# A twelve-tile ring for the transposed weights, value products in four parts, and a new order within a step of the attention stage

**Trace summary.** One profiled execution on the slowest core, in us unless ns is written; L12 is line 12 of the kernel. 1 busy time (PEld: TensorE's weight loads), 2 busy tenths in 40 slices (PEclk: granted clock), 3 DMA queues, 4 the chain that ended last, 5 costly groups with the idle time before them and its releaser, 6 DMA issues. The chain is left out here.

```text
span 3846.8 us, 73715 instructions
## 1 busy us (share of the span) xinstructions
PE 3321.4 (86%) x22950; PEld 2130.6 (55%) x22950; DVE 2837.3 (74%) x6369; ACT 2571.3 (67%) x5953; POOL 2356.1 (61%) x6025
## 2 busy tenths in 40 slices
PE   7999999995888898878898757889988888888798
PEld 4444454443555566655655645555665555566466
DVE  6777767764788888578888867888885688886354
ACT  3444445544778888677889747888886678898221
POOL 2666666664766667576666547766666666666232
PEclk9999999996899999789999968999997799999899
DMA  3222222225555553355565234556534455641110
GB/s 126 87 104 88 88 93 99 93 82 168 144 157 163 169 154 84 112 152 161 168 175 136 65 87 141 161 168 178 138 88 116 132 165 163 172 123 42 54 33 28
DMA packets 363390, 467.03 MB, mean 121 GB/s; under 512 B 29461, under 2 KB 295061, under 8 KB 362521
## 3 DMA queue, kind: packets, MB, share of 16 engines
q1 hardware_dynamic: 362904, 461.54, 40.9%
HBM read 227.09 MB, written 234.36 MB: 120 GB/s over the span
## 5 line engine op out<-in xcount | busy, mean ns | idle before, releaser
L1081 ACT ACTIVATE junk<-D,nt 128x252 int8<-128x252 f32 (+57 forms) x1440 | 1069.3, 744 | 87.4 <-POOL nt L1172 65.2
L994 PE MATMUL banks<-kr,E 128*128 128x128 f32 (+1 forms) x4672 | 718.8, 303 | 145.2 <-issue 64.9
L994 PEld LDWEIGHTS banks<-kr,E 128*128 128x128 f32 (+1 forms) x4672 | 612.3, 205 | 280.2 <-issue 236.7
L967 PE MATMUL banks<-Sg,kpre 128*128 128x109 f32 (+51 forms) x1568 | 638.1, 506 | 26.3 <-POOL maskb L1236 13.6
L1104 ACT ACTIVATE AT<-banks 128x512 f32<-128x512 f32 (+3 forms) x768 | 347.0, 480 | 372.0 <-PE banks L994 210.0
L953 PE MATMUL banks<-kT,qT 64*128 64x343 f32 (+11 forms) x880 | 403.1, 541 | 166.7 <-DVE Sn L1310 157.5
L1335 DVE SCALAR_TENSOR_TENSOR W<-SG,sgn,W 128x76 f32<-128x76 int8 (+14 forms) x480 | 427.1, 929 | 126.7 <-POOL W L1191 124.9
L1310 DVE COPY Sn<-banks 128x686 f32<-128x686 f32 (+11 forms) x440 | 373.8, 849 | 182.7 <-PE banks L954 174.9
L585 DVE RECIPROCAL a_share<-a_share 128x512 f32<-128x512 f32 x128 | 419.9, 3324 | 70.3 <-POOL a_share L529 36.7
L1014 PE MATMUL banks<-AT,V 128*64 128x64 f32 x9216 | 379.8, 237 | 88.9 <-issue 72.7
L1081 ACT ACTIVATE SG<-D,nt 128x76 int8<-128x76 f32 (+14 forms) x480 | 356.6, 746 | 107.9 <-DVE hit L1350 107.3
(11 more groups left out here) (197 smaller groups left out, 5636.3 us busy)
## 6 DMA issues: line engine op xcount, KB each, us to landing
score_scratch<-Sn SPq DMA_DIRECT2D x96, 343.0 KB, 3.3
q_scratch<-a_share SPq DMA_DIRECT2D x32, 512.0 KB, 2.8
v_scratch<-a_share SPq DMA_DIRECT2D x32, 512.0 KB, 3.7
k_scratch<-a_share SPq DMA_DIRECT2D x32, 512.0 KB, 2.7
gate_scratch<-a_share SPq DMA_DIRECT2D x32, 512.0 KB, 2.8
kT<-k_scratch SPq DMA_DIRECT2D x32, 512.0 KB, 4.7
gateT<-gate_scratch SPq DMA_DIRECT2D x32, 512.0 KB, 11.9
qT<-q_scratch SPq DMA_DIRECT2D x31, 512.0 KB, 6.3
```

The costliest lines, as they stand in the source:

```text
L967: out = nc.tensor.matmul(bank[:, 0:c], kpre[:].rearrange("p h r -> p (h r)"), Sg[:, g % 3, c0:c1], start=True, stop=not diagonal)
L994: out = nc.tensor.matmul(ps[5 + i % 2][0:rows, c % 4 * P:(c % 4 + 1) * P], E[:, g % 4, c * P:c * P + rows], kr[:, g % 4, :], start=True, s ...
L1081: nc.scalar.activation(out, D[:, e, 1:1 + n], ACT.Sign, bias=nt[:, r, e:e + 1], scale=-1.0, accum_out=cnt[:, r, e:e + 1]).then_inc(s[f"cnt ...
```

**Old kernel.**

- median of 3 executions: 3849.13 us (3848.22 to 3856.22)
- profiled execution, its own time: 3848.61 us
- span of its profile: 3846.8 us
- TensorE busy: 3321.4 us (86%)
- VectorE busy: 2837.3 us (74%)
- ScalarE busy: 2571.3 us (67%)
- GpSimd busy: 2356.1 us (61%)
- mean granted TensorE clock: 0.924 of full speed

**Reference program.**

```python
# x: (B=4, n=1024, 256), H=16 heads of 64, 4 memory keys, TOPK=64
q, k, v = heads(x @ Wq), heads(x @ Wk), heads(x @ Wv)
k, v = concat(mem_k, k), concat(mem_v, v)
dots = einsum('bhid,bhjd->bhij', l2norm(q), l2norm(k)) * 10
dots = einsum('hg,bgij->bhij', W_pre_th, dots)          # mix over heads
dots = where(causal, mask_value, dots)
vk = top_k(dots, 64)[0][..., -1:]                       # 64th largest of a row
attn = softmax(where(dots < vk, mask_value, dots))
attn = einsum('hg,bgij->bhij', W_post_th, attn)         # mix over heads again
out = einsum('bhij,bhjd->bhid', attn, v) * head_scale
out = out * sigmoid(x @ Wg + bg)
x = x + out @ Wo
```

**Patch.**

`AT` becomes a ring of twelve tiles (96 rows instead of 64), so that the copies of the first four tiles of a half wait for the products of the half before the last one, and those of the last four for the half before. A half that wraps round the end of the ring is read in two pieces of 32 rows by one matmul, and its result is multiplied with the gates in two operations. The products come in four parts instead of two: part 0 in step 8+4hb, parts 1 and 2 in the next step, part 3 in the one after; the multiplication with the gates and the projection move one step later, to other places in the step. All four engines get other orders. The last line, a smaller reserve for descriptors of transfers, leaves the memory that the ring takes.

```diff
+RING = 12
+PARTS = 4
+def wraps(hb):
+    return 8 * hb % RING > RING - 8
...
+    UT = [0]
+    for hb in range(2 * NB):
+        UT.append(UT[-1] + (2 if wraps(hb) else 1))
...
-        AT = sb("AT", [P, IB, H, P // 2])
+        AT = sb("AT", [P, IB, H, RING * R8])
...
@@ values(hb, part_), TensorE @@
-                        pe.wait_ge(s["ut"], hb)
-                for p in range(4 * part_, 4 * part_ + 4):
+                        pe.wait_ge(s["ut"], UT[hb])
+                half, first = RING * R8 // 3, 8 * hb % RING * R8
+                last = half if wraps(hb) else 2 * half
+                for p in range(part_ * HP // PARTS, (part_ + 1) * HP // PARTS):
...
-                            out = nc.tensor.matmul(ps[7][lo:lo + DH, p * DH:(p + 1) * DH],
-                                                   V[:, c, h * DH:(h + 1) * DH], AT[:, c, h, :], start=(c == 0),
+                            into = ps[7][lo:lo + DH, p * DH:(p + 1) * DH]
+                            if not wraps(hb):
+                                rows = AT[:, c, h, first:first + 2 * half]
+                            else:
+                                into = into.rearrange("p (g n) -> p g n", g=2)
+                                rows = AT[:, c, h, :].rearrange("p (g n) -> p g n", g=3)[:, 0:3:2, :]
+                            out = nc.tensor.matmul(into, V[:, c, h * DH:(h + 1) * DH], rows, start=(c == 0),
...
@@ TensorE, step k @@
-                held = (k - 5) % 4 == 0
-                if k >= 9 and (k - 9) % 4 == 0 and (k - 9) // 4 < 2 * NB:
-                    values((k - 9) // 4, 1)
                 if k < S:
                     mix(2 * k, k - 3)
+                if k >= 9 and (k - 9) % 4 == 0 and (k - 9) // 4 < 2 * NB:
+                    values((k - 9) // 4, 1)
                 units(G, slots[0])
...
-                if k >= 14 and (k - 14) % 8 == 0 and (k - 14) // 8 < NB:
-                    project((k - 14) // 8)
                 units(G, slots[1])
+                if k >= 10 and (k - 10) % 4 == 0 and (k - 10) // 4 < 2 * NB:
+                    values((k - 10) // 4, 3)
+                if k >= 9 and (k - 9) % 4 == 0 and (k - 9) // 4 < 2 * NB:
+                    values((k - 9) // 4, 2)
                 if k >= 8 and (k - 8) % 4 == 0 and (k - 8) // 4 < 2 * NB:
                     values((k - 8) // 4, 0)
                 units(G, slots[2])
+                if k >= 15 and (k - 15) % 8 == 0 and (k - 15) // 8 < NB:
+                    project((k - 15) // 8)
...
@@ turned(g), ScalarE @@
-                if t == 0 and hb >= 1:
-                    act.wait_ge(s["av"], hb)
+                if t % 4 == 0 and hb + t // 4 >= 2:
+                    act.wait_ge(s["av"], hb - 1 + t // 4)
...
-                        out = nc.scalar.activation(AT[:, c0:c0 + c, :, t * R8:(t + 1) * R8],
+                        out = nc.scalar.activation(AT[:, c0:c0 + c, :, g % RING * R8:(g % RING + 1) * R8],
...
@@ ScalarE, step k @@
-                held = (k - 5) % 4 == 0
-                if 0 <= k - 5 < S and not held:
-                    turned(2 * (k - 5))
                 if searched(k - 2):
                     count(2 * (k - 2), 3)
                     count(2 * (k - 2) + 1, 3)
-                if searched(k - 1):
-                    count(2 * (k - 1) + 1, 1)
-                if 0 <= k - 5 < S and held:
+                if 0 <= k - 5 < S:
                     turned(2 * (k - 5))
                 if searched(k - 1):
                     count(2 * (k - 1), 1)
+                    count(2 * (k - 1) + 1, 1)
+                if 0 <= k - 3 < S:
+                    exps(2 * (k - 3))
                 if 0 <= k - 5 < S:
                     turned(2 * (k - 5) + 1)
                 if 0 <= k - 3 < S:
-                    exps(2 * (k - 3))
                     exps(2 * (k - 3) + 1)
...
@@ GpSimd, step k @@
+                if searched(k - 1):
+                    better(k - 1, 1)
                 if 0 <= k - 3 < S and 2 * (k - 3) % (IB * TPB) < 4:
                     cleared(k - 3)
-                if searched(k - 1):
-                    better(k - 1, 1)
...
+                if searched(k - 2):
+                    distance(k - 2)
                 if 0 <= k - 4 < S:
                     spread(2 * (k - 4))
-                if searched(k - 2):
-                    distance(k - 2)
+                if searched(k - 1):
+                    based(k - 1, 2)
                 if 0 <= k - 4 < S:
                     spread(2 * (k - 4) + 1)
                 if searched(k):
                     first(k)
-                if searched(k - 1):
-                    based(k - 1, 2)
-                if searched(k):
                     first_base(k)
...
@@ gated(hb), VectorE @@
+                made = ps[7][:].rearrange("p (c r) -> p c r", c=HP)
+                if wraps(hb):
+                    for i in range(2):
+                        rows = slice(o + i * P // 4, o + (i + 1) * P // 4)
+                        nc.vector.tensor_tensor(gT[:, :, rows], made[:, :, (1 - i) * P // 4:(2 - i) * P // 4],
+                                                gT[:, :, rows], ALU.mult).then_inc(s["ut"], 1)
...
@@ VectorE, step k @@
-                if k >= 9 and (k - 9) % 4 == 0 and (k - 9) // 4 < 2 * NB:
-                    gated((k - 9) // 4)
-                if k % 8 == 7 and k // 8 + 2 < NB:
-                    key_mean(k // 8 + 2)
                 if k < S:
                     take(2 * k, k - 3)
                 scored(G, slots[0])
+                if k % 8 == 7 and k // 8 + 2 < NB:
+                    key_mean(k // 8 + 2)
...
                     closest(2 * (k - 2) + 1)
+                    picked(k - 2)
                 scored(G, slots[2])
+                if 0 <= k - 3 < S:
+                    found = verdict(k - 3) if searched(k - 3) else None
+                    threshold(k - 3, found)
+                    select(2 * (k - 3))
+                if k >= 10 and (k - 10) % 4 == 0 and (k - 10) // 4 < 2 * NB:
+                    gated((k - 10) // 4)
                 if k >= 15 and (k - 15) % 8 == 0 and (k - 15) // 8 < NB:
                     residual((k - 15) // 8)
-                if 0 <= k - 3 < S:
-                    found = verdict(k - 3) if searched(k - 3) else None
-                if searched(k - 2):
-                    picked(k - 2)
-                if 0 <= k - 3 < S:
-                    threshold(k - 3, found)
-                    select(2 * (k - 3))
...
-    nc = bacc.Bacc("TRN2", target_bir_lowering=False, num_devices=1)
+    nc = bacc.Bacc("TRN2", target_bir_lowering=False, num_devices=1, dynamic_dma_scratch_size=256)
```

More of the change, by code:

```diff
@@ L1019, in values @@
                                 lo = DH * (h % 2)
-                                out = nc.tensor.matmul(ps[7][lo:lo + DH, (p + 1) * DH - R8:(p + 1) * DH],
+                                out = nc.tensor.matmul(ps[7][lo:lo + DH, p * DH + last - R8:p * DH + last],
                                                        V[0:MEM, ib + 1, h * DH:(h + 1) * DH], ATt[:, h, :],
                                                        start=False, stop=(ib == 0))
-                if part_ == 1:
+                if part_ == PARTS - 1:
                     out.then_inc(s["av"], 1)
             def project(G):
-                pe.wait_ge(s["ut"], 2 * (G + 1))
+                pe.wait_ge(s["ut"], UT[2 * (G + 1)])
                 for p in range(HP):
@@ L1040, in _ @@
                     slots = unit_slots(G)[4 * (k % 8):4 * (k % 8) + 4]
+                if k < S:
+                    mix(2 * k, k - 3)
                 if k >= 9 and (k - 9) % 4 == 0 and (k - 9) // 4 < 2 * NB:
                     values((k - 9) // 4, 1)
-                if k < S:
-                    mix(2 * k, k - 3)
                 units(G, slots[0])
-                if 0 <= k - 5 < S and held:
-                    post(2 * (k - 5) + 1)
-                if 0 <= k - 5 < S and not held:
+                if 0 <= k - 5 < S:
                     post(2 * (k - 5) + 1)
@@ L1410, in gated @@
                 dve.wait_ge(s["g_in"], 16 * (G + 1))
-                nc.vector.tensor_tensor(gT[:, :, o:o + P // 2], ps[7][:].rearrange("p (c r) -> p c r", c=HP),
-                                        gT[:, :, o:o + P // 2], ALU.mult).then_inc(s["ut"], 1)
+                made = ps[7][:].rearrange("p (c r) -> p c r", c=HP)
[4 more added lines that the diff above has]
+                                                gT[:, :, rows], ALU.mult).then_inc(s["ut"], 1)
+                else:
+                    nc.vector.tensor_tensor(gT[:, :, o:o + P // 2], made, gT[:, :, o:o + P // 2],
+                                            ALU.mult).then_inc(s["ut"], 1)
             def residual(G):
```

**Effect.** Run time went down by 3.1%.

The changed kernel takes 3727.98 us (median of 4, 3718.58 to 3744.58) against 3852.68 us for the kernel before in the same comparison (median of 4); the ratio is 0.9692, 95% interval 0.9658 to 0.9726. That is 119 us less (0.0308 x 3852.68). The profiled execution took 3744.58 us, the slowest of the four, so its trace shows some 17 us less of the gain than the medians do.

What follows compares the result with a forecast made beforehand. No engine saturated: three near it in wide blocks, the chain between engines setting the step in narrow ones. Gain 106 us less 21 us is 85 us; 3849 - 85 = 3764 us, predicted as 3765 us, range 3695 to 3840 us.

Steps and rivals of the forecast that it cites:

- removed waits: Half-block ends: ScalarE's 156.8 us and VectorE's 106.3 us of waits for value products nearly vanish; about 106 us counted as gained.
- a fifth: Share of the 106 us given back, 21 us, for products staying on TensorE and ScalarE's 205.3 us turned-weights wait possibly growing.
- The products were taken to stay as they were on TensorE: Wide blocks: the value products stay on TensorE, which has only 37 of 300 us idle; a reason for giving back a fifth.
- The added costs: Gate multiplication: 0.69 us each; every third half wraps and needs two shorter ones instead; the added cost was called small.
- The other orders: The other moves within the step were counted as neutral, with no time gained or lost.
- this danger: New orders make ScalarE or TensorE wait once more per step: 0.5 us in 256 steps, 128 us, near 3892 us; slower 0.13.

**Why the time fell, and where the prediction was right and wrong.**

The forecast was 3765 us, in a range of 3695 to 3840 us; measured are 3727.98 us against 3852.68 us, so direction and range held, with 119 us gained where 85 us were forecast.

**The main cause is how TensorE's value products are laid over the steps, not the release of a buffer.** Before, half of a half block's products stood in one piece in each of two successive steps, some 4.9 us a piece in the widest blocks, and everything that the other engines needed next from TensorE came behind them. With the ring, the products in quarters over three steps, and the multiplication with the gates and the projection a step later, but with none of the new orders on ScalarE and GpSimd, the kernel took 3721 us against 3842 us (ratio 0.9681, interval 0.9644 to 0.9717), which is all of the gain. With all of this kept, and only the products in halves over two steps, it took 3855 us against 3840 us, no gain. Of the 3.4% between these two, spreading over three steps with one long piece gave 2.2%, and four short pieces in two steps 1.0%. The second step of the products shows it most: 14.7 us before, 13.0 us after, in the wide blocks. The granted clock can be a part of this, as its mean over the profiled execution was 0.924 before and 0.929 after, and how large a part was not separated. It is not the whole: a wide block at a clock of 0.97 in both took 106.02 us before and 102.93 us after, with TensorE busy for 95.62 and 95.76 us.

**The step that failed: removed waits were counted as time gained.** The prediction said that ScalarE's 156.8 us of waits for the products and VectorE's 106.3 us at the gates would vanish and that what both engines lose, 106 us, would come back less a fifth; the fifth was to cover, among others, that ScalarE's wait for turned weights could grow. They did vanish, to nothing and to 1.3 us. But with the ring alone, ScalarE's stop gone, the kernel took 3837 us against 3842 us: its wait for turned weights rose from 205.3 to 366.5 us, the whole of what had left and not a fifth, since TensorE ran those turnings behind the same products. And with VectorE's stop at the gates taken away too, by moving the gates a step later and the second half of the products behind the first mixing of scores in the step, it took 3855 us against 3840 us; VectorE then waited 238.0 us for score units, the pieces of the next block's scores, 169.5 us before. Both waits were names for one thing, TensorE being late in two steps out of four (before, in the wide blocks, these two took 13.1 and 14.7 us, the others 11.8 and 12.0 us). That the sum came near is luck: the two waits that it was made of, taken away by themselves, gave nothing.

**The products were taken to stay as they were on TensorE.** The prediction used them as a reason to give back a fifth. Their time did stay (a product matmul has a median of 222 ns in both traces), but their places were what gained, a term that the sum did not have.

**The added costs were rightly small.** Wrapped halves cost 0.83 us in two multiplications in place of 0.69 us, 3 us in all, and their matmuls take as long as the others (median 222 ns each). The smaller reserve for descriptors was in the kernel with the ring alone too, and changed nothing there.

**The other orders were counted as neutral.** With ring and quarters in place that is right: 0.9681 without them and 0.9692 with them, intervals that overlap nearly whole. By themselves they cost 32 us (ratio 1.0083). The prediction named this danger, one more wait of ScalarE or TensorE in every step, but at 128 us. Which wait it is stays open. Without the ring ScalarE's wait for the products at the copy of turned weights was 305.8 us instead of 145.7 us; but with the ring that wait is gone, and with the products in halves and the gates early the orders still cost 30 us (ratio 1.0078). So it is the new places of products and gates that take the cost away, and not the ring.

**What the ring is for.** Alone it is worth nothing, and with halves over two steps the kernel took 3853 us without it and 3855 us with it. But in the loop's order the last quarter stands in the step after ScalarE's first copy of the next half. In one buffer of 64 rows that copy waits for the last quarter, and TensorE's turnings, which stand ahead of that quarter, wait for the copy, so neither could go on. So the spread over three steps needs the ring; this is read from the program, and the spread without a ring was not tried.

The Trainium skill, "Perfetto Trace Analysis", section "Optimization Strategy", says of the same gap repeating on the engine that should be saturated that it "can mean there isn't enough SBUF/PSUM for the next tile to be allocated". The gap of ScalarE at the end of each half looked like that, and here the measurement says otherwise: half as much buffer again, alone, has a ratio of 0.9993 (0.9966 to 1.002). The same section advises to find what blocks the engine and how to make that start sooner, and that is what the four pieces do; the trace agrees, with 14.7 us down to 13.0 us in that step.

What stays open: how the gain divides between the late gates and the late projection as such was not measured, since they moved together in every run that moved them. Together, with halves, they brought none; whether the quarters bring the gain without them was not tried.

**What to carry to other kernels.**

Where engines run their instructions in order, a wait for a buffer is worth removing only if what the engine needs next is ready; ask what the producer had ahead of it. Cut a long periodic block on the busiest engine into pieces and lay them over as many steps as the data allow, with the work that others wait for in between; a larger buffer is the means to that, not the gain. Test moves of order together with the layout that they rely on: the orders that cost 32 us here by themselves, and 30 us with the larger buffer, cost nothing once the long block was cut and spread.

**What the hardware showed that was not expected.**

TensorE's granted clock in the narrow blocks moves the time of a block by more than the change does. In the view by windows of the kernel after, this is the start of the first batch, and then the block of the third width in the first and in the third batch:

```profile
880.00:940.00 60.00, 29.49 (x110) 19.02 (x110) 24.00 (x119) 20.83 (x91) 28.98 (x107) 0.50 0.57 153
```

```profile
991.18:1063.95 72.77, 63.87 (x397) 40.67 (x396) 47.65 (x175) 48.77 (x162) 45.69 (x185) 0.74 0.48 137
...
2289.77:2349.69 59.92, 50.13 (x391) 32.34 (x389) 47.21 (x178) 48.39 (x164) 46.41 (x187) 0.94 0.58 164
```

The same work takes 72.77 us at a mean clock of 0.74 and 59.92 us at 0.94; the clock has two levels, 1.2 and 2.4 GHz, and these are mixtures of them. Before it, at the start of the batch, TensorE was busy for only 29.49 of 60 us, and the clock granted there was 0.50. In the kernel before, the block of the first batch took 61.12 us at 0.92, and there it is the fourth batch that has a long one:

```profile
986.09:1047.21 61.12, 50.47 (x386) 32.91 (x386) 48.31 (x175) 47.98 (x164) 46.91 (x187) 0.92 0.55 158
...
2976.14:3049.51 73.37, 61.38 (x389) 39.92 (x389) 48.19 (x176) 48.03 (x164) 47.07 (x187) 0.75 0.46 131
```

So against the profile of before two blocks of this width, in the first and the second batch, are some 11 us longer and one is 13 us shorter, while the wider ones, but for one that kept its time, are shorter by 2 to 10 us. The Trainium skill, "TensorE: Matmul & The Clock Gate", section "HAM oscillation — how this bites in real kernels", tells of kernels whose waits between bursts of matmuls bring the lower clock back; the rows agree in so far as the low clock follows the stretch with the least work for TensorE. Why it lasts through one batch's third block and not through another's is not shown by any run here.
